# Spare matmuls on TensorE at the head of two attentions

## The chip, the cores and the metric

The kernel runs on the 8 cores of one Trainium2 chip. Two cores share one sequence of the batch of four; each of them computes everything that both need and then only its own half of the queries in the second attention and in the last feed-forward stage. No core waits for another one. The metric is the device time of one execution in microseconds (us), that of the slowest core. TensorE's clock shows two levels here, 1.2 and 2.4 GHz, which the profile writes as a granted clock of 0.50 and 1.00; a value between them is a mean over a stretch.

Engine names are those of the profile: PE is TensorE's matmul, PEld its weight load, DVE is VectorE, ACT is ScalarE, POOL is GpSimd, SP is SyncE, whose queue issues most of the DMAs.

## The reference, cut to what matters

```
x = x + 0.5 * ffn0(layernorm(x))         # routed low-rank experts, top 1 of 8
x = x + attention0(layernorm(x))         # 32 query heads of 16, one key/value head
x = x + 0.5 * ffn0(layernorm(x))
x = x + 0.5 * ffn1(layernorm(x))         # dense layer and 4 low-rank experts, softmax gate
x = x + attention1(layernorm(x))         # 32 heads of 16, each with its own keys and values
x = x + 0.5 * ffn1(layernorm(x))

# either attention:
scores = q @ k.T * scale + slope[head] * (key position - query position)   # causal
attn   = softmax(scores)                 # over the keys
out    = (attn @ v) @ Wo
```

x is 4 sequences of 512 tokens of 512 numbers in float32. Softmax needs the maximum of every row of scores before the exponentials.

## The kernel before, in words

The instructions of each engine stand in one written order, and engines wait for each other by semaphores. An attention cuts its 32 heads into `UNITS` = 8 units of `UH` = 4 heads and passes twice over the scores of each unit.

**The first pass** finds the maxima. `max_scores` (L548, L550) multiplies queries by keys for one group of rows after another, adds the causal mask with one more matmul (the identity as weights, the mask as moving operand), and writes into three PSUM banks, `turning`, in turn; a group waits until DVE has read the group three before it (`item_read`). DVE takes each group's maxima in `maxima` (L1057), then cuts them into three bf16 parts in `split_max` (four small operations, L1068 to L1074). `max_rows` (L560) turns the parts on PE, ACT copies them to `nm_rows` (L835), and a DMA on SP's queue (`load_max`, L1332) puts them under the queries as three more rows of the contraction.

**The second pass** computes the scores with the maxima already subtracted: `scores` (L577 to L588) into `pS`, where each of two buffers is two PSUM banks, of which `Z[0]` is the first; ACT takes the exponentials (L843), and `values` (L601) multiplies them by the values.

In the first attention (`ATT0`, tag `m_`) a unit has 11 groups in the first pass, 5 of which (`half`) stand ahead in the order, and 6 pieces in the second. In the second attention (`ATT1`, tag `h_`) a unit has 6 groups, of which 4 stand ahead, and 4 pieces.

Around **the head of an attention** PE's order is this. The query and key projections run first (L401); ACT and DVE cut each of their results into three bf16 parts (`high`, `middle`, `low`; L795 to L818, L1039 to L1046), and SP's and POOL's queues load them as stacks of queries and keys (L387). For the first attention:

```
for t in range(QT):
    last = pe.transpose(Z[3][...], v_first[...], ...)          # L706
...
max_scores(ATT0, 0, 0, len(ATT0.groups))     # first unit's maxima
max_rows(ATT0, 0)
pe.wait_ge(ones_in, 1)
units(ATT0)
```

In the second attention `max_scores(ATT1, 0, ...)` stands between the projections 5 and 6 of 8, and `max_rows(ATT1, 0)` between 6 and 7. `units` begins with the part of the second unit's maxima that stands ahead, and goes on with the first unit's second pass:

```
max_scores(at, 1, 0, at.half)
for n in range(UNITS):
    scores(at, n, 0)                         # waits for load_max of unit n
    ...
    scores(at, n, 1)
    if ahead: max_scores(at, n + 1, at.half, mid)
```

On DVE's side the order at the head is: the first unit's maxima, its split, then the rest of the projections' cutting (`low` of the fifth projection in the first attention, of the fifth to eighth in the second), and only then the maxima of the second unit. On SP's the first `load_max` stands behind the loads of the first five query stacks.

`keep_busy` (L419) is there already: matmuls of 512 bf16 columns into `Z[3]`, whose result nobody reads, at some places in the feed-forward stages.

Of the kernel before, what the change touches and what calls it, by code (L numbers as in the profile page):

```python
# [31 lines left out]
P = 128  # L32
# [101 lines left out]
def macaron(nc, w, out):  # L134
    ctx = ExitStack()

    def sb(name, shape, dt=F32, c=ctx):
        return c.enter_context(nc.sbuf_tensor(name, shape, dt))
# [7 lines left out]
    def sems(tag, names):  # L146
        return {n: sem(tag + n) for n in names.split()}
# [7 lines left out]
    with ctx:  # L155
# [3 lines left out]
        ident, identb = sb("ident", [P, P]), sb("identb", [P, P], BF16)  # L159
# [94 lines left out]
        Z = [pS[t // 2][:, t % 2, :] for t in range(QT)]  # L254
# [32 lines left out]
        for at in (ATT0, ATT1):  # L287
            s = sems(at.tag, "proj hi_done rest_done mid_done lo_done again_done ready bank_read s_split max_split rows_out max_in slopes_in s_ready exp_done pv_done o_done "
                             "gathered inverted inv_out inv_in norm_done s_norm out_done x_done " + ("s_bias" if at.own_k else "kv_in v_in v_ready v_read"))
# [14 lines left out]
        TURNS = len(turning)  # L304
        EARLY_KEYS = (0, 2)
        EARLY = 2

        def tile_of(t):
            return slice(t * P, (t + 1) * P)
# [4 lines left out]
        def head_items(at):  # L314
            return HEAD1 if at.own_k else HEAD0
# [46 lines left out]
        def item_read(eng, at, item):  # L362

            s = AT[at.tag]
            if item[0] == "M":
                eng.wait_ge(s["rows_out"], item[1] + 1)
            else:
                eng.wait_ge(s["bank_read"], at.max_at[item] + 1)

        def stack_loaded(eng, at, n):  # L370
            eng.wait_ge(AT[at.tag]["slopes_in"], 16)
            eng.wait_ge(AT[at.tag]["loaded"][n % STACKS], (UH + n // STACKS * (UH + 1)) * 16)
            if at.own_k:
                eng.wait_ge(AT[at.tag]["keys_loaded"][n % STACKS], (n // STACKS + 1) * UH * 16)
# [14 lines left out]
        def queries(at, n):  # L389
            return (Qs1 if at.own_k else Qs0)[:, n % STACKS]  # L390
# [4 lines left out]
        with nc.Block() as block:  # L395
            @block.tensor
            def _(pe):
# [17 lines left out]
                def keep_busy(count):  # L415


                    for _ in range(count):
                        pe.matmul(Z[3].rearrange("p (k q) -> p k q", q=P), identb[:],  # L419
                                  identb[:].unsqueeze(1).broadcast_to([P, 512 // P, P]), start=True, stop=True)  # L420

                def turn_rows(tag, t):
# [111 lines left out]
                def max_scores(at, n, lo, hi):  # L534

                    s = AT[at.tag]
                    for g in range(lo, hi):
                        if g == 0:
                            stack_loaded(pe, at, n)
                        item = ("A", n, g)  # L540
                        if at.at[item] >= 3:
                            item_read(pe, at, at.items[at.at[item] - 3])
                        qt, heads = at.groups[g]
                        wide, mask = at.keys(g), causal_own if at.own_k else causal
                        masked = SHARERS * P if at.own_k else P
                        view = turning[at.at[item] % 3][:, 0:len(heads) * wide].rearrange("p (h k) -> p h k", k=wide)
                        for i, j in enumerate(heads):
                            pe.matmul(view[:, i, :], queries(at, n)[0:MAX0, j, tile_of(qt)],  # L548
                                      keys(at, n, j, MAX0, slice(0, wide)), start=i == 0, stop=False)
                        pe.matmul(view[:, :, wide - masked:wide], identb[:],  # L550
                                  mask[:].unsqueeze(1).broadcast_to([P, len(heads), masked]),
                                  start=False, stop=True).then_inc(s["ready"], 1)
# [61 lines left out]
                def units(at):  # L614
                    G, NP, s = len(at.groups), len(at.pieces), AT[at.tag]
                    mid = (at.half + G + 1) // 2
                    max_scores(at, 1, 0, at.half)
                    for n in range(UNITS):
                        ahead, after = n + 1 < UNITS, n + 2 < UNITS
                        two = NP - QT  # L620
                        scores(at, n, 0)
                        if n == 0:
                            pe.wait_ge(s["rest_done"], len(head_items(at)) - 1)
                            if not at.own_k:
                                pe.wait_ge(s["v_read"], 1)
                        scores(at, n, 1)
                        if ahead:
                            max_scores(at, n + 1, at.half, mid)
                        if two:
                            scores(at, n, 2)  # L630
                            if ahead:
                                max_scores(at, n + 1, mid, G)
                            scores(at, n, 3)
                            values(at, n, 0)
                        else:
                            if ahead:
                                max_scores(at, n + 1, mid, G)
                            values(at, n, 0)
                        scores(at, n, 2 + two)
                        if ahead and two:  # L640
                            max_rows(at, n + 1)
                        if not ahead:
                            output(at, 0, range(EARLY))
                        values(at, n, 1)
                        if ahead and not two:
                            max_rows(at, n + 1)
                        scores(at, n, 3 + two)
                        if not ahead:
                            output(at, 1, range(EARLY))
                        if after:  # L650
                            max_scores(at, n + 2, 0, 2)
                        values(at, n, 2)
                        if after:
                            max_scores(at, n + 2, 2, at.half)
                        if not ahead:
                            for t in range(2, at.rows - 1):
                                output(at, t, range(EARLY))
                        values(at, n, 3)

                    pe.wait_ge(s["exp_done"], UNITS * NP)  # L660
                    gather(at, UNITS - 2)
                    for t in range(at.rows):
                        output(at, t, range(EARLY if t < max(2, at.rows - 1) else 0, CHUNKS - 1))
                        if t == 0:
                            gather(at, UNITS - 1)
# [34 lines left out]
                s = AT["m_"]  # L700
# [28 lines left out]
                s = AT["h_"]  # L729
# [783 lines left out]
```

## Time and profile before

| | |
|---|---|
| median of 3 runs | 358.17 us (356.4 to 361.54) |
| the profiled execution | 355.81 us |
| span of its slowest core, core 1 | 353.6 us |
| spans of all cores | 346.4 to 353.6 us |
| busy share on core 1 | PE 84%, DVE 62%, ACT 36%, POOL 26% |
| mean granted clock of the cores | 0.907 to 0.934 |

The trace is that of one execution. A span goes from a core's first to its last instruction. Engines are called busy over whole instructions; matmuls overlap, so that a matmul's own duration is longer than the distance to the next one, and it is that distance which counts in a row of them. A row of the timeline gives start, duration, engine, line, operation, output and inputs, and in brackets the idle time of the engine ahead of it with what ended it. A row of the chain gives start, share of the time and the work that the end of the span hung on. In a row of windows the columns are PE, PEld, DVE, ACT and POOL busy (with instructions), then the granted clock, the DMA share and GB/s.

### The profile page before, as it was taken

To read this page: it belongs to the slowest core of one execution; us is meant where nothing else is said; L and a number is where in the kernel's file an instruction comes from. 1 tells how busy PE (TensorE), PEld (TensorE's weight loads), DVE (VectorE), ACT (ScalarE), POOL (GpSimd) and SP (SyncE) were. 2 spreads that over 40 slices of the span, in tenths; PEclk is the share of its full clock that TensorE was granted. 3 is DMA by queue.
4 is the path that set the end of the run, shared out by engine and by line. 5 is a ranking of instruction groups with operands and counts; after the bars stand their busy time and mean duration, and the time that the engine had idled before them with its cause. 6 is when DMAs were issued, how large, how long until landed. Compare 5 with 4: busy or idle time off the path is not lost.

```text
span 353.6 us, 5358 instructions; the slowest of 8 cores (346.4 to 353.6 us)
## 1 busy us (share of the span) xinstructions
PE 297.6 (84%) x1912; PEld 177.3 (50%) x1912; DVE 220.3 (62%) x631; ACT 125.8 (36%) x220; POOL 91.2 (26%) x168
## 2 busy tenths in 40 slices
PE   1959696989979898898689999999839897979496
PEld 1737672433333233254466667788525453536273
DVE  5798557667785679116979425706666684731852
ACT  1251282445645365620121111216465343451010
POOL 1230000795575547554200000005322220000000
PEclk9979889699998899999899887999978998988789
DMA  7850043107373543510530000103521542200001
GB/s 184 240 160 2 0 134 101 62 8 239 127 252 97 175 113 99 174 51 27 196 69 3 1 15 15 32 0 112 157 67 55 157 145 82 86 24 3 0 0 59
DMA packets 22403, 31.15 MB, mean 88 GB/s; under 512 B 6175, under 2 KB 14396, under 8 KB 22115
## 3 DMA queue, kind: packets, MB, share of 16 engines
q1 hardware_dynamic: 18249, 18.23, 17.6%
q0 software_dynamic: 4128, 12.59, 11.1%
q8 instruction: 15, 0.25, 0.3%
q14 instruction: 11, 0.09, 0.1%
HBM read 15.74 MB, written 4.99 MB: 59 GB/s over the span
## 4 chain that ended last, share of the span: by engine, by line
PE 55%; DVE 28%; DMA 5%; ACT 4%; issue 4%; SPq 3%; ACTq 0%; DVEq 0%
PE Y L401 14%; DVE neg_max L1057 12%; PE S L401 8%; PE Y L601 6%; PE Y L548 5%; PE S L585 3%; PE Y L427 3%; PE S L577 2%; PE S L419 2%; PE Y L550 2%; PE Y L448 2%; DMA x<-in_x 2%; PE Y L471 2%; SPq L387 2%; DMA Qs<-nm_rows 2%
## 5 line engine op out<-in xcount | busy, mean ns | idle before, releaser
L1057 DVE TENSOR_REDUCE neg_max<-Y 128x1 f32<-128x512 f32 (+3 forms) x136 | 81.1, 652 | 37.3 <-PE Y L550 37.1
L843 ACT ACTIVATE probs<-S 128x1024 f32<-128x1024 f32 (+1 forms) x80 | 62.0, 805 | 28.7 <-PE S L579 14.3
L601 PE MATMUL Y<-probs,vv 128*32 128x128 f32 (+5 forms) x512 | 40.6, 392 | 1.3 <-ACT probs L843 0.9
L387 POOL DMA_DIRECT2D Ks<-k_parts x32 | 16.3, 516 | 96.7 <-DVE k_parts L1046 75.1
L548 PE MATMUL Y<-k_all,Qs 102*128 102x128 bf16 (+3 forms) x128 | 30.8, 320 | 4.1 <-DVE neg_max L1057 3.5
L585 PE MATMUL S<-Qs,k_all 105*128 105x512 bf16 x80 | 29.6, 403 | 1.0 <-ACT probs L843 0.7
L427 PE MATMUL Y<-ident,xhat 128*128 128x128 f32 x88 | 14.9, 321 | 17.2 <-DVE xhat L949 17.2
L548 PE MATMUL Y<-Ks,Qs 102*128 102x256 bf16 (+1 forms) x64 | 19.0, 346 | 7.2 <-DVE neg_max L1057 5.7
L550 PE MATMUL Y<-causal,identb 128*128 128x128 bf16 (+2 forms) x88 | 22.9, 260 | 0.0
L427 PEld LDWEIGHTS Y<-ident,xhat 128*128 128x128 f32 x88 | 12.0, 165 | 20.5 <-DVE xhat L949 12.0
L548 PEld LDWEIGHTS Y<-k_all,Qs 102*128 102x128 bf16 x128 | 11.8, 102 | 20.4 <-DVE neg_max L1057 9.8
L577 PE MATMUL S<-Qs,Ks 105*128 105x256 bf16 (+3 forms) x128 | 17.3, 262 | 4.5 <-DMA Qs<-nm_rows 4.5
L585 PEld LDWEIGHTS S<-Qs,k_all 105*128 105x128 bf16 x80 | 8.1, 101 | 24.9 <-ACT probs L843 9.8
L601 PEld LDWEIGHTS Y<-probs,vv 128*32 128x32 f32 x512 | 10.3, 110 | 18.6 <-ACT probs L843 9.3
L835 ACT CAST nm_rows<-Y 48x128 bf16<-48x128 f32 (+1 forms) x16 | 4.1, 257 | 38.6 <-PE Y L560 38.6
L857 ACT COPY o_raw<-Y 128x512 f32<-128x512 f32 (+1 forms) x16 | 7.7, 480 | 28.3 <-PE Y L601 28.3
L958 DVE TENSOR_TENSOR act_low<-Y,act_high 128x512 fp32r<-128x512 f32 x14 | 9.1, 685 | 12.5 <-ACT act_high L752 12.5
L1111 DVE RECIPROCAL den<-S 128x128 f32<-128x128 f32 x6 | 5.7, 951 | 17.7 <-PE S L610 17.7
L752 ACT COPY xT<-Y 128x512 f32<-128x512 f32 x8 | 4.5, 588 | 31.3 <-PE Y L427 31.3
L550 PE MATMUL Y<-causal_own,identb 128*128 128x256 bf16 (+1 forms) x48 | 15.5, 324 | 0.0
L752 ACT CAST act_high<-Y 128x512 fp32r<-128x512 f32 x14 | 7.7, 591 | 21.8 <-PE Y L427 21.7
L935 DVE BATCH_NORM_STATS2 ln_stats<-x 128x6 f32<-128x512 f32 x20 | 13.0, 682 | 3.3 <-DMA x<-in_x 3.2
(231 smaller groups left out, 667.4 us busy)
## 6 DMA issues: line engine op xcount, KB each, us to landing
Qs<-q_parts SPq DMA_DIRECT2D x32, 96.0 KB, 2.1
Ks<-k_parts POOLq DMA_DIRECT2D x32, 96.0 KB, 2.3
Qs<-q_parts SPq DMA_DIRECT2D x32, 48.0 KB, 1.9
x<-in_x SPq DMA_DIRECT2D x4, 256.0 KB, 4.9
w_q<-in_wq SPq DMA_DIRECT2D x1, 1024.0 KB, 10.9
w_o<-in_wo SPq DMA_DIRECT2D x1, 1024.0 KB, 8.6
staged<-in_w_q POOLq DMA_DIRECT2D x2, 512.0 KB, 4.7
staged<-in_w_v POOLq DMA_DIRECT2D x2, 512.0 KB, 5.1
```

Source lines behind the costliest of these rows:

```text
L387: eng.dma_start(stack[0:SLOPE0, n % STACKS, j, :], slots[(n % 2) * UH + j::CH]).then_inc(out_sem, 16)
L401: last = pe.matmul(dst, a, b, start=start and i == 0, stop=stop and i == len(factors) - 1)
L427: last = pe.transpose(Y[t][:, k * P:(k + 1) * P], xhat[:, t, k * P:(k + 1) * P], ident[:])
L548: pe.matmul(view[:, i, :], queries(at, n)[0:MAX0, j, tile_of(qt)], keys(at, n, j, MAX0, slice(0, wide)), start=i == 0, stop=False)
L550: pe.matmul(view[:, :, wide - masked:wide], identb[:], mask[:].unsqueeze(1).broadcast_to([P, len(heads), masked]), start=False, stop=True) ...
L577: pe.matmul(bank[:, b, :], keys(at, n, j, USED, tile_of(kt)), queries(at, n)[:, j, kt * at.width:at.queries], start=b == 0, stop=False)
L585: last = pe.matmul(bank, keys(at, n, 0, USED, tile_of(kt)), queries(at, n)[:, :, tile_of(qt)], start=True, stop=qt != kt)
L601: last = pe.matmul(pO[32 * j:32 * (j + 1), kt * at.width:at.queries], v, probs_for(at, kt, j), start=kt == 0, stop=kt == QT - 1)
L752: act.copy((xT if tag in ("a_", "b_") else act_high)[:, :, tile_of(t)], Y[t][:].rearrange("p (k q) -> p k q", k=KC)).then_inc(s["xt_high"], 1)
L843: act.activation(probs_of(at, kt, members), scores_view(at, i), ACT.Exp, scale=SCORE_SCALE).then_inc(s["exp_done"], 1)
L935: return dve.bn_stats(stats[:, t, :], x_of(tag)[:, t, :])
L1057: dve.tensor_reduce(neg_max[:, qt, heads[0]:heads[0] + m], turning[at.at[item] % 3][:, 0:m * wide].rearrange("p (h k) -> p h k", h=m), AX. ...
```

## The change

A helper `keep_warm` issues spare matmuls of 512 bf16 columns (identity by repeated identity) into `Z[0]`. In the first unit of either attention PE waits for the third projection's rest to be taken out of its bank (`rest_done`), issues 10 of them ahead of the wait for the first stack (`stack_loaded`), and one more ahead of every group of the first unit's maxima; and 10 more stand between the second unit's first maxima and the first unit's second pass. Per attention that is 31 spares in the first (10 + 11 + 10) and 26 in the second (10 + 6 + 10).

```
+        WARM = 10
...
+                def keep_warm(count):
+
+                    for _ in range(count):
+                        pe.matmul(Z[0].rearrange("p (k q) -> p k q", q=P), identb[:],
                                   identb[:].unsqueeze(1).broadcast_to([P, 512 // P, P]), start=True, stop=True)
...
                     for g in range(lo, hi):
                         if g == 0:
+                            if n == 0:
+                                pe.wait_ge(s["rest_done"], 3)
+                                keep_warm(WARM)
                             stack_loaded(pe, at, n)
+                        if n == 0:
+                            keep_warm(1)
                         item = ("A", n, g)
                         if at.at[item] >= 3:
                             item_read(pe, at, at.items[at.at[item] - 3])
...
                     max_scores(at, 1, 0, at.half)
+                    keep_warm(WARM)
                     for n in range(UNITS):
```

## Rows read from the trace of the kernel before

**Rows 1.** Spans and mean granted clock of the cores.
```profile
core 1: 353.6 us, clock 0.907
...
core 3: 346.4 us, clock 0.934
```

**Rows 2.** The page's chain that ended last, share of the span by engine.
```profile
PE 55%; DVE 28%; DMA 5%; ACT 4%; issue 4%; SPq 3%; ACTq 0%; DVEq 0%
```

**Rows 3.** Chain of waits, core 1, head of the first attention: start us, us, what.
```profile
53.79 0.34 PE S L706 x4
...
54.72 6.14 DVE neg_max L1057 x11
...
66.60 1.28 PE S L585 x3
...
70.82 1.29 DVE neg_max L1057 x2
```

**Rows 4.** Timeline of PE, core 1, first attention, from its first maxima.
```profile
54.07 0.40 PE L548 MATMUL Y<-k_all,Qs 102*128 102x128 bf16 x4
...
61.79 0.24 PE L560 MATMUL Y<-identb,nm_parts 128*48 128x128 bf16 x1 [2.22 <-DVE nm_parts L1074]
...
64.55 0.50 PE L548 MATMUL Y<-k_all,Qs 102*128 102x384 bf16 x1 [0.47 <-DVE neg_max L1057]
...
65.54 0.63 PE L585 MATMUL S<-Qs,k_all 105*128 105x512 bf16 x1
...
69.06 0.40 PE L585 MATMUL S<-Qs,k_all 105*128 105x512 bf16 x1
```

**Rows 5.** Timeline of DVE, SP's queue and ACT in the same stretch.
```profile
54.72 6.13 DVE L1057 TENSOR_REDUCE neg_max<-Y 128x4 f32<-128x512 f32 x11 [2.54 <-PE Y L550]
...
62.34 12.94 SPq L1332 DMA_DIRECT2D Qs<-nm_rows  x2
...
67.07 1.94 ACT L843 ACTIVATE probs<-S 128x1024 f32<-128x1024 f32 x2 [3.33 <-PE S L585]
...
68.35 1.63 DVE L1057 TENSOR_REDUCE neg_max<-Y 128x1 f32<-128x384 f32 x3 [1.74 <-PE Y L550]
```

**Rows 6.** Windows, core 1: busy times, then granted clock, DMA share, GB/s.
```profile
59.60:61.70 2.10, 0.00 (x0) 0.00 (x0) 1.96 (x8) 0.00 (x0) 0.00 (x0) 1.00 0.00 0
62.30:69.00 6.70, 6.23 (x24) 2.59 (x22) 4.21 (x9) 3.19 (x5) 4.71 (x8) 0.50 0.26 81
...
260.30:267.00 6.70, 4.04 (x22) 2.46 (x26) 4.21 (x8) 3.57 (x7) 0.00 (x0) 0.50 0.04 11
```

**Rows 7.** Chain of waits, core 1: existing spares (L419) at full and at half clock.
```profile
190.38 1.73 PE S L419 x8
...
336.20 1.71 PE S L419 x4
```

**Rows 8.** Timeline of PE, core 1, second attention.
```profile
248.37 0.38 PE L548 MATMUL Y<-Ks,Qs 102*128 102x256 bf16 x2 [1.25 <-DMA Qs<-q_parts]
...
249.75 0.39 PE L548 MATMUL Y<-Ks,Qs 102*128 102x512 bf16 x1
...
262.96 0.61 PE L548 MATMUL Y<-Ks,Qs 102*128 102x512 bf16 x1 [5.72 <-DVE neg_max L1057]
...
263.57 0.63 PE L577 MATMUL S<-Qs,Ks 105*128 105x256 bf16 x2
```

**Rows 9.** Chain of waits, core 1, second attention.
```profile
249.00 1.90 DVE neg_max L1057 x3
...
251.45 2.78 PE S L401 x12
...
254.42 0.26 ACT nm_rows L835
...
266.38 1.34 DVE neg_max L1057 x2
...
276.52 2.39 DMA Qs<-nm_rows
```

More of the change, by code:

```diff
@@ L306, in macaron @@
         EARLY = 2
+        WARM = 10
         def tile_of(t):
@@ L419, in keep_busy, with keep_warm @@
                         pe.matmul(Z[3].rearrange("p (k q) -> p k q", q=P), identb[:],
+                                  identb[:].unsqueeze(1).broadcast_to([P, 512 // P, P]), start=True, stop=True)
+                def keep_warm(count):
+                    for _ in range(count):
+                        pe.matmul(Z[0].rearrange("p (k q) -> p k q", q=P), identb[:],
                                   identb[:].unsqueeze(1).broadcast_to([P, 512 // P, P]), start=True, stop=True)
@@ L538, in max_scores @@
                         if g == 0:
+                            if n == 0:
+                                pe.wait_ge(s["rest_done"], 3)
+                                keep_warm(WARM)
                             stack_loaded(pe, at, n)
+                        if n == 0:
+                            keep_warm(1)
                         item = ("A", n, g)
@@ L617, in units @@
                     max_scores(at, 1, 0, at.half)
+                    keep_warm(WARM)
                     for n in range(UNITS):
```

## The prediction

> **What bounds the kernel now.** I read the spans first [rows 1]: the cores differ by 7 us in one execution although all run the same program, and the lower a core's mean granted clock, the longer it takes; core 1, with 0.907, is the slowest, and every row below is from it. The share of the chain by engine [rows 2] puts 55% on PE and 28% on DVE, and DMA with 5% is nowhere near. For this change one stretch in either attention matters, and there the chain and the timeline have to be read side by side.
>
> At the head of the first attention the chain runs through PE without a hole: the transposes of the values at 53.79, then at once the first unit's maxima, then eleven reductions on DVE, 6.14 us [rows 3]. PE's row at 54.07 carries no idle bracket [rows 4]: the stack had landed, and PE waits for nothing there. DVE does wait, 2.54 us, and for PE [rows 5]. The wait that a reader expects "at the head" stands elsewhere: 2.22 us ahead of 61.79 for DVE's split, and 0.47 us ahead of 64.55 for a bank [rows 4]. The windows show what follows: in the gap the clock is still granted in full (1.00, the 2.4 GHz level), and from 62.30 to 69.00 it is 0.50, the 1.2 GHz level [rows 6]. The first unit's second pass starts at 65.54 in it. ACT has then waited 3.33 us for PE and DVE waits 1.74 us for PE [rows 5]: PE sets the pace exactly where ten of the spares are put.
>
> At the head of the second attention PE does wait, 1.25 us for a DMA of queries [rows 8]. A second hole of 5.72 us, ahead of 262.96, belongs to DVE and ACT, which cut the last projections [rows 8]; behind it the clock is at 0.50 until 267.00 [rows 6], and the second pass starts in that at 263.57 [rows 8].
>
> **The change, part by part.** *Price of one spare.* It has the shape of the spares that the kernel already runs: 8 in 1.73 us, 0.216 each at full clock, 4 in 1.71 us, 0.43 each at half clock [rows 7].
>
> *Ten and one ahead of the first maxima, first attention.* They stand behind the transposes and ahead of the first real matmul, at full clock: 11 x 0.216 = 2.38 us. Nothing covers them, since PE had no wait there [rows 4]; DVE starts 2.38 us later [rows 5], and its eleven reductions are the chain [rows 3]. The added wait for `rest_done` costs nothing, because DVE is through with the first four projections when its 2.54 us of idleness begin; behind it in PE's order stands only this attention. The other ten, one before each later group, lie beside DVE: a group of 512 columns with a mask of 128 needs 0.27 us of PE at the spares' rate, with its spare 0.49, against 6.13 / 11 = 0.56 us of DVE per group [rows 5], with three banks between them. Were DVE faster than that, each would cost its 0.2.
>
> *Ten ahead of the first unit's second pass, first attention.* The question is at which clock they run. The spares between the groups fill PE until DVE's last bank is free, but the gap of 2.22 us behind it stays: it is DVE's last reductions and split. Behind it PE at full clock would only finish the three groups with a free bank sooner and wait longer for the fourth, since DVE starts that unit's reductions after its cutting whatever PE does. So PE is idle for more of that stretch than before, and I take the clock to be low when the spares begin. Before, it was low until 69.00, 4.45 us after unbroken work had begun at 64.55; 0.99 us of that work stood ahead of the second pass at 65.54 [rows 4]. That leaves 3.46 us: eight spares at 0.43 and two at 0.216, 3.87 us, all on PE's path. In return the second pass and the three groups behind it, 3.52 us at half clock before (65.54 to 69.06, [rows 4]), take half, 1.76 less. Net 2.11. Bounds: all ten at full clock with that gain kept, 2.16 - 1.76 = +0.40; all ten at half clock and no gain, 4.30. I take the value between, since the row nearest to it is the return of the clock in this very stretch. The maxima's DMA is no cover: it is issued at 62.34 [rows 5] and such a load took 2.39 us [rows 9], so it landed before 65.54.
>
> *Head of the second attention.* Eleven spares, 2.38 us, against 1.25 us of waiting: PE starts 1.13 later. The first three groups have free banks and gain two more spares, 0.43, where the fourth started 1.38 us behind the first [rows 8] and their 2816 columns alone take 1.19 at that rate, so 0.19 is slack; DVE's pace, 1.90 / 3 = 0.63 per group [rows 9], against 0.55 for PE with its spare gives some of that back. I take 1.4 in all. That reaches the end: the projection behind the groups, at 251.45, and the turned maxima stand in PE's order, ACT resumes its cutting only behind them, at 254.42 [rows 9], and that leads to 262.96. Between 1.1 and 1.8.
>
> *Ten ahead of its second pass.* The hole of 5.72 us is not filled, because spares go with the first unit's groups alone, and PE at that time stands in the second unit's. So the clock is low again. It was low until 267.00, 4.04 us after the work began at 262.96, 0.61 of them ahead of 263.57: 3.43 us, again eight at 0.43 and two at 0.216, 3.87 us. Gain: 263.57 to 267.00 at half clock, 3.43 us, becomes half, 1.7. Net 2.17; bounds 2.16 - 1.7 = +0.46 and 4.30. DVE's next reductions, at 266.38 on the chain [rows 9], wait for it, and through ACT and SP's queue the load at 276.52.
>
> *What is late next.* SP and POOL get no new work; the loads of later stacks move with PE. In neither attention does the chain turn to something that stood still meanwhile, so I let the delays through.
>
> Sum: 2.38 + 2.11 + 1.4 + 2.17 = 8.06. Against the profiled execution, 355.81 with a span of 353.6, that is 363.9; the median of the runs, 358.17, lies 2.4 above the profiled one, and on it the forecast is **366.3 us**.
>
> The Trainium skill (TensorE: Matmul & The Clock Gate, section "Back-to-back issue gap") puts a sustained stream with 512 columns at about 131 ns per matmul. By it, as an estimate, the eleven spares of the first head would be 1.44 and the second head about 0.3, and the sum 6.0. The rows have 0.216 for the same instruction in a row of eight, and I keep to them [rows 7].
>
> **The rivals.** *The clock holds* (not slower by what can be told). Place: the gaps of 2.22 and 5.72 us; it decides if the clock is still 1.00 when the second pass's spares begin. Then both second passes pay 0.40 and 0.46, and the sum is 2.38 + 0.40 + 1.4 + 0.46 = 4.6: 362.8, 1.3% above before. For it speaks that PE is denser ahead of the gap; against it that the gap of 2.22 us was followed by half clock [rows 6] and stays, and that the other one has no spares at all. The Trainium skill (the same page, section "Loop structure matters more than you think") says that copies by DVE between bursts leave PE warm, where a long wait for a DMA cools it. By that rule this rival would win, 362.8; the trace disagrees, for the gap behind which the clock fell is one of DVE's.
>
> *The second passes have slack* (not slower). If ACT and DVE were busy elsewhere when the second pass starts, its spares would be free and the clock's gain kept: 2.38 - 1.76 + 1.4 - 1.7 = +0.3, 358.5. It decides where DVE's idle time before 68.35 is zero; the rows have 1.74, and ACT 3.33 [rows 5].
>
> *The clock comes back too late.* All twenty at half clock, the scores as slow as before: 2.38 + 4.30 + 1.4 + 4.30 = 12.4, 370.6. That needs the clock to return 1 us later than in either stretch of before.
>
> **How the numbers follow.** A difference of 2%, 7.2 us here, is about what a measurement of this kernel can tell from no change. Forecast 0.68, clock held 0.16, slack 0.05, late clock 0.11. The forecast's own range is 363.5 to 369: the clock's return may move by 1 us in either pass, the second head by 0.3, and the median of a few runs by about 1.5, and some four fifths of it lie above 365.3. Over all cases 361 to 370.5 leaves out the slack and the end of the late clock. Slower by over 2%: 0.68 x 0.8 + 0.10 = 0.64. Faster by over 2% would need 7 us where no case gains any: 0.03. Within 2%: 0.33.
>
> **What would show it.** In the changed trace: ten or eleven spares in a block ahead of the first maxima, and DVE's idle time before its first reduction in the first attention longer by 2.4; PE without a wait for the stack in the second. The granted clock at 0.50 when the second blocks of ten begin, these spares 0.43 apart at first and 0.216 at the end; the scores behind them at full clock; DVE's wait for the second pass longer than 1.74. The forecast is wrong if the clock stays at 1.00 through the gaps (then a lower sum), if DVE's reductions in the heads get slower, or if the chain shows a DMA or POOL ahead of PE where it showed PE.

## The result, and the profile after

The changed kernel is slower: 370.05 us, median of 5 runs (366.4 to 388.19), against 358.17, a ratio of 1.0318, 95% interval [1.027, 1.0367]. Timed again beside the last experiments it gave 1.0259 [1.0192, 1.0326]. The forecast was 366.3, its range 361.0 to 370.5, its sign "slower by over 2%"; 370.05 lies 0.45 under the upper end.

A run's time is that of its slowest core, so with runs that differ by some us it can't resolve a term of one. I use a second figure beside the ratio, the **mean span of a core**: the spans of all cores in all timed runs of a kernel, averaged. Cores with a mean granted clock under 0.885 are left out, since several cores at once fall into that now and then, whatever the kernel. The kernel before has 352.4, 353.1 and 353.0 us in the three sessions; the changed one 362.1 in the last, 9.1 us more, with a standard error of 0.5.

The profiled run took 371.82 us, with a span of 369.6. Spans and mean granted clock of two of its cores, the slowest and the fastest (of before: [rows 1]):

```profile
core 2: 358.4 us, clock 0.931
...
core 7: 369.6 us, clock 0.906
```

The page's chain that ended last, share of the span by engine:

```profile
PE 58%; DVE 26%; DMA 6%; ACT 4%; issue 4%; SPq 2%; ACTq 0%; DVEq 0%
```

PE's share has grown from 55% [rows 2]. The chain of waits of core 7 (start us, us, what) at the head of the first attention says with what:

```profile
53.94 2.48 PE S L426 x11
...
56.90 6.15 DVE neg_max L1070 x11
...
67.94 4.07 PE S L426 x10
...
80.25 3.90 DMA Qs<-nm_rows
84.20 0.39 PE S L597
```

L426 is the new spare. Both blocks stand on the chain whole. The eleven cost 2.48, the ten behind them 4.07, near the 4.3 that ten cost at half clock [rows 7]. The third thing is not a spare: a load of turned maxima, 3.90 us, that PE reaches in the next unit before it has landed; PE's own wait for it is 0.41 us (at 84.20 below).

Timeline of PE on core 7, the rows that answer to [rows 4] and [rows 8] (start, us, line, operation, and in brackets the idle time before it and who ended it):

```profile
53.87 2.55 PE L426 MATMUL S<-identb 128*128 128x512 bf16 x11
...
63.97 0.24 PE L572 MATMUL Y<-identb,nm_parts 128*48 128x128 bf16 x1 [2.22 <-DVE nm_parts L1087]
...
66.73 0.50 PE L560 MATMUL Y<-k_all,Qs 102*128 102x384 bf16 x1 [0.86 <-DVE neg_max L1070]
...
67.73 4.28 PE L426 MATMUL S<-identb 128*128 128x512 bf16 x10
...
79.64 0.24 PE L572 MATMUL Y<-identb,nm_parts 128*48 128x128 bf16 x1 [2.19 <-DVE nm_parts L1087]
...
84.20 0.39 PE L597 MATMUL S<-Qs,k_all 105*128 105x512 bf16 x1 [0.41 <-DMA Qs<-nm_rows]
...
256.46 2.55 PE L426 MATMUL S<-identb 128*128 128x512 bf16 x11
...
273.79 0.61 PE L560 MATMUL Y<-Ks,Qs 102*128 102x512 bf16 x1 [5.72 <-DVE neg_max L1070]
274.40 4.47 PE L426 MATMUL S<-identb 128*128 128x512 bf16 x10
```

The holes of 2.22 and 5.72 us are there to the hundredth, behind all the spares that were meant to keep PE from cooling. PE no longer waits at the second head (1.25 us in [rows 8]). The windows of core 7 (stretch, its length, busy us and instructions of PE, PEld, DVE, ACT and POOL, then granted clock, DMA share, GB/s) show what the holes did:

```profile
63.20:64.90 1.70, 0.93 (x9) 0.70 (x10) 1.32 (x6) 0.50 (x2) 0.00 (x0) 0.99 0.00 0
65.00:71.70 6.70, 5.84 (x19) 2.15 (x17) 3.42 (x6) 0.90 (x2) 5.23 (x8) 0.50 0.25 81
71.80:80.00 8.20, 6.01 (x38) 2.30 (x40) 6.09 (x10) 3.59 (x5) 7.75 (x14) 1.00 0.00 0
...
273.10:279.90 6.80, 6.11 (x20) 2.76 (x21) 2.42 (x5) 0.00 (x0) 0.00 (x0) 0.50 0.01 2
```

The clock is at its 1.2 GHz level from 65.0 to 71.7 and from 273.1 to 279.9, as it was in [rows 6], 2.7 us later than before in the first attention. On this core nine of the ten spares run at half clock in the first attention and all ten in the second. The second pass behind them runs at full clock in the first attention; in the second its first 1.2 us are still at half. Over the cores, 9 or 10 of the ten are at half clock in the first attention; in the second it is 5 or 6 on four cores and 10 on the other four. VectorE's rows there hold the surprise; under them GpSimd's:

```profile
56.90 6.14 DVE L1070 TENSOR_REDUCE neg_max<-Y 128x4 f32<-128x512 f32 x11 [3.67 <-PE Y L562]
63.07 0.18 DVE L1081 CAST nm_parts<-neg_max 128x16 bf16<-128x16 f32 x1
...
73.36 3.45 DVE L1070 TENSOR_REDUCE neg_max<-Y 128x1 f32<-128x384 f32 x6 [4.55 <-PE Y L562]
76.84 0.70 DVE L1081 CAST nm_parts<-neg_max 128x16 bf16<-128x16 f32 x1
77.57 0.63 DVE L1083 TENSOR_TENSOR nm_rest<-neg_max,nm_parts 128x16 f32<-128x16 f32 x1
78.24 0.66 DVE L1085 CAST nm_parts<-nm_rest 128x16 bf16<-128x16 f32 x1
78.93 0.65 DVE L1087 TENSOR_TENSOR nm_parts<-nm_rest,nm_parts 128x16 bf16<-128x16 f32 x1
```

```profile
69.69 5.50 POOL L1307 TENSOR_TENSOR w_o_low<-w_o,w_o_high 128x256 fp32r<-128x256 f32 x8
75.26 1.43 POOL L1252 CAST cut_high<-staged 128x256 fp32r<-128x256 f32 x4
76.77 2.77 POOL L1256 TENSOR_TENSOR cut_low<-staged,cut_high 128x256 fp32r<-128x256 f32 x4
```

DVE's idle time before its second reductions rose from 1.74 [rows 5] to 4.55. Then the split of unit 1's maxima, four instructions on 16 elements a partition, takes 0.63 to 0.70 us each, where the same cast of unit 0 took 0.18. A subtraction of GpSimd takes 2.77 / 4 = 0.69: each small instruction of DVE lasts as long as the big one beside it. The split of unit 1, busy time of the four instructions averaged over the cores, is 1.61 us before and 2.39 after.

**Lengths of stages**, means over the eight cores of one profile each, cut at instructions that both kernels have. "Turned" is PE's matmul that turns a unit's split maxima.

| stage | before | after | after, second profile |
|---|---|---|---|
| values' transposes to first maxima | 0.35 | 2.73 | 2.73 |
| first reduction to first score matmul | 10.83 | 15.04 | 15.04 |
| first score to unit 1 turned | 8.44 | 7.70 | 7.71 |
| unit 1 turned to unit 2 turned | 10.46 | 11.19 | 11.32 |
| unit 2 turned to unit 7 turned | 57.66 | 56.61 | 56.04 |
| between the attentions | 75.93 | 78.98 | 78.80 |
| second attention: first maxima to unit 0 turned | 5.79 | 6.14 | 6.14 |
| unit 0 turned to first score matmul | 9.42 | 13.20 | 13.55 |
| first score to unit 1 turned | 5.30 | 3.87 | 4.04 |

"Between the attentions" runs from the addition of the input to the second attention's first maxima, so PE's later start there is in it. Single cores differ much in the longer stages: unit 2 to unit 7 takes 57.1 to 58.3 us before and 54.5 to 58.4 after.

### The profile page after: what moved, and what is told of

Same layout as the page of the kernel before. It is cut to its first block, busy times and chain, and to the rows that moved or that the text cites. A ratio compares the mean times of both kernels' runs of the same rounds, so it can differ in the third digit from the quotient of the medians.

```text
span 369.6 us, 5473 instructions; the slowest of 8 cores (358.4 to 369.6 us)
## 1 busy us (share of the span) xinstructions
PE 311.0 (84%) x1969; PEld 184.4 (50%) x1969; DVE 220.9 (60%) x631; ACT 125.7 (34%) x220; POOL 90.1 (24%) x168
## 3 DMA queue, kind: packets, MB, share of 16 engines
q0 software_dynamic: 4128, 12.59, 10.2%
## 4 chain that ended last, share of the span: by engine, by line
PE 58%; DVE 26%; DMA 6%; ACT 4%; issue 4%; SPq 2%; ACTq 0%; DVEq 0%
PE Y L402 15%; DVE neg_max L1070 11%; PE S L402 10%; DMA Qs<-nm_rows 5%; PE Y L613 4%; PE S L426 4%; PE Y L560 4%; PE Y L434 3%; PE S L597 3%; PE S L420 3%; PE S L589 2%; PE Y L562 2%; PE Y L478 2%; PE Y L455 2%; DVE ln_stats L948 2%
## 5 line engine op out<-in xcount | busy, mean ns | idle before, releaser
L613 PE MATMUL Y<-probs,vv 128*32 128x128 f32 (+5 forms) x512 | 41.4, 402 | 1.6 <-ACT probs L856 1.3
L597 PE MATMUL S<-Qs,k_all 105*128 105x512 bf16 x80 | 30.4, 416 | 3.1 <-DMA Qs<-nm_rows 2.6
L560 PE MATMUL Y<-k_all,Qs 102*128 102x128 bf16 (+3 forms) x128 | 29.2, 305 | 3.5 <-DVE neg_max L1070 3.3
L434 PEld LDWEIGHTS Y<-ident,xhat 128*128 128x128 f32 x88 | 12.4, 169 | 20.6 <-DVE xhat L962 11.3
L562 PE MATMUL Y<-causal,identb 128*128 128x128 bf16 (+2 forms) x88 | 21.9, 249 | 0.0
L589 PE MATMUL S<-Qs,Ks 105*128 105x256 bf16 (+3 forms) x128 | 15.3, 242 | 5.3 <-DMA Qs<-nm_rows 5.3
L426 PE MATMUL S<-identb 128*128 128x512 bf16 x57 | 19.5, 465 | 0.0
```

What stands on the lines that cost most here:

```text
L426: pe.matmul(Z[0].rearrange("p (k q) -> p k q", q=P), identb[:], identb[:].unsqueeze(1).broadcast_to([P, 512 // P, P]), start=True, stop=True)
L434: last = pe.transpose(Y[t][:, k * P:(k + 1) * P], xhat[:, t, k * P:(k + 1) * P], ident[:])
L562: pe.matmul(view[:, :, wide - masked:wide], identb[:], mask[:].unsqueeze(1).broadcast_to([P, len(heads), masked]), start=False, stop=True) ...
L589: pe.matmul(bank[:, b, :], keys(at, n, j, USED, tile_of(kt)), queries(at, n)[:, j, kt * at.width:at.queries], start=b == 0, stop=False)
L597: last = pe.matmul(bank, keys(at, n, 0, USED, tile_of(kt)), queries(at, n)[:, :, tile_of(qt)], start=True, stop=qt != kt)
L613: last = pe.matmul(pO[32 * j:32 * (j + 1), kt * at.width:at.queries], v, probs_for(at, kt, j), start=kt == 0, stop=kt == QT - 1)
```

## The experiments

Ratios are to the kernel before in the same session with 95% intervals; "mean" is the difference of the mean span of a core, with its standard error.

| kernel | ratio | mean, us |
|---|---|---|
| 1: single spares only | 0.9987 [0.9935, 1.0038] | +0.4 (0.3) |
| 2: blocks at the heads only | 1.0129 [1.0078, 1.0181] | +3.3 (0.3) |
| 3: blocks ahead of the second passes only | 1.0105 [1.0037, 1.0173] | +4.8 (0.5) |
| 4: spares in the real gaps | 0.9991 [0.995, 1.0033] | +0.1 (0.4) |
| 5: the change, GpSimd later | 1.0258 [1.0169, 1.0346] | +8.4 (0.5) |
| 6: GpSimd paced, no spares | 1.0033 [0.9955, 1.0112] | +1.3 (0.4) |
| 7: gaps and pacing | 0.9961 [0.9884, 1.0038] | -1.2 (0.4) |
| 8: gaps and GpSimd in another order | 0.9975 [0.9935, 1.0015] | -1.2 (0.3) |
| 9: that order, no spares | 1.0067 [1.0028, 1.0105] | +1.6 (0.3) |
| 10: the second attention's gap only | 0.9957 [0.9914, 1.0001] | -2.3 (0.3) |
| 11: the change again | 1.0259 [1.0192, 1.0326] | +9.1 (0.5) |

**The change in its three parts (1 to 3).** The theory is the forecast: the blocks stand on PE's path, and the gaps stay. Its rivals: the single spares hold the clock; the second passes have slack.

The wait for `rest_done` stays in all three.

```diff
 # 1: of the change only this stays
+                        if n == 0:
+                            keep_warm(1)
 # 2: only this
+                                pe.wait_ge(s["rest_done"], 3)
+                                keep_warm(WARM)
 # 3: only this, ahead of the first unit's second pass
+                    keep_warm(WARM)
```

> Only the single spares ahead of the first unit's groups stay, the three blocks of ten are gone. Theory (a spare costs what PE's order makes it cost; the clock is not held): one spare of 0.22 us ahead of the first maxima of the first attention, some 0.3 us at the second head, the clock low behind the same two gaps; 0.5 to 1 us slower than before, which is within what can be told. Rival (single spares keep the clock up through the gaps): the first unit's second pass at full clock in both attentions, 2 to 3.5 us faster than before.

> Only the blocks of ten ahead of the first maxima stay. Theory: 10 x 0.216 = 2.16 us in the first attention and 2.16 less the 1.25 us of waiting = 0.9 in the second, 3.1 us slower, and nothing else of the two heads changes. Rival (a loss that any denser TensorE brings, by a lower clock in the stages behind): a loss well above 3.1 us, spread over the feed-forward stages.

> Only the blocks of ten ahead of the first unit's second pass stay. Theory: about 3.9 us of spares each, less the gain of a second pass at full clock, 1.4 to 1.8 us each: 2.1 and 2.4 us, and up to 1.1 us more in the first attention where the split of the second unit's maxima now falls beside POOL's subtractions; 4.2 to 5.7 us slower. Rival (the second pass has slack): 0 to 1 us slower.

The singles cost nothing that the ratio can tell, and do not hold the clock through the gap: in kernel 1 the clock falls behind the same gap, on core 4 in this window.

```profile
63.00:69.50 6.50, 5.48 (x21) 2.29 (x19) 4.33 (x8) 2.89 (x4) 4.97 (x8) 0.51 0.26 84
```

The heads cost +2.17 us in the first attention (to the first maxima), and their mean, +3.3, leaves about 1.1 for the second; I had written 3.1. The passes cost +2.56 in the first attention (first reduction to unit 1 turned, 19.27 to 21.83) and +2.0 in the second, and the mean is +4.8. Both rivals fall. The three means make 0.4 + 3.3 + 4.8 = 8.5, against 9.1 for the change: within their errors the parts add up. Stage by stage they do not quite: the block ahead of the first attention's second pass costs 2.56 alone and 3.47 in the change (15.04 + 7.70 against 10.83 + 8.44). Alone, the first part of that is 14.70 - 10.83 = 3.87, with 7 to 10 of the ten spares at half clock.

**Spares where PE really waits (4, 10).** If an idle TensorE is what drops the clock, spares belong in the holes of 2.22 and 5.72 us, and nowhere else. The edit is to the kernel before; 4 also has 6 spares ahead of the fourth group of the second unit in the first attention, where PE waited 0.47 us [rows 4]. The wait for `rest_done` stays.

```diff
+                        if n == 1 and g == 3:
+                            keep_warm(HOLE[at.tag])    # 4: 6 and 25, 10: 0 and 25
...
+                keep_warm(WARM)    # 4 alone, ahead of the turning of unit 0's maxima
```

> Spares in the waits themselves and nowhere else: 10 between the first unit's last maxima and the turning of them (first attention), 6 and 25 ahead of the fourth group of the second unit's maxima (first and second attention), where TensorE waited 0.5 to 1.4 us and 5.7 us. Theory: the clock stays at 1.00 through both heads, the second pass runs at full clock, nothing of the spares lies on the path: 3 to 4 us faster than before. Rival (DVE, ACT and the DMA of the maxima carry the head, and a fast TensorE only waits longer): within 1 us of before, though the clock is at 1.00.

> The kernel before with 25 spares in one place, ahead of the fourth group of unit 1's maxima in the second attention, where TensorE waits for VectorE anyway and no subtraction of GpSimd runs. Theory (a spare is free in a real gap and what it buys is the held clock): from the turned maxima of unit 0 to those of unit 1 12.85 us against 14.72, and the mean span of a core 1.5 to 1.9 us under that of before, ratio 0.994 to 0.997. Rival (the held clock is given back by a low stretch later in that attention): the same local gain, no change of the span, ratio 1.000.

In the second attention it does what it should. Kernel 10, core 0, PE's timeline and the window behind it:

```profile
259.01 5.56 PE L427 MATMUL S<-identb 128*128 128x512 bf16 x25
264.92 0.39 PE L560 MATMUL Y<-Ks,Qs 102*128 102x512 bf16 x1 [0.35 <-DVE neg_max L1069]
```

```profile
265.20:269.00 3.80, 3.47 (x40) 1.94 (x38) 3.42 (x9) 1.73 (x2) 0.00 (x0) 1.00 0.00 0
```

25 spares, 5.56 us, fill the 5.72 of before, PE still waits 0.35 for DVE, and the second pass finds the clock at 1.00. From unit 0 turned to unit 1 turned it is 12.85 us against 14.72, and the mean is 2.3 us lower: the gain reaches the end. The ratio, 0.9957, is at the edge of what its interval can tell.

In the first attention kernel 4 held the clock as well on five of its cores (2, 3, 4, 6 and 7), and still gained nothing. Core 4: its window, then DVE's split of unit 1, then GpSimd:

```profile
64.50:72.00 7.50, 6.01 (x36) 2.22 (x34) 7.12 (x13) 3.56 (x4) 7.41 (x12) 1.00 0.24 70
```

```profile
70.11 0.65 DVE L1081 CAST nm_parts<-neg_max 128x16 bf16<-128x16 f32 x1
...
72.15 0.66 DVE L1087 TENSOR_TENSOR nm_parts<-nm_rest,nm_parts 128x16 bf16<-128x16 f32 x1
```

```profile
67.25 5.51 POOL L1307 TENSOR_TENSOR w_o_low<-w_o,w_o_high 128x256 fp32r<-128x256 f32 x8
```

The maxima of unit 1 are reduced 2 us sooner, and so their split falls whole into GpSimd's eight subtractions; unit 1 is turned only 0.7 us sooner after the first score, and the stage behind it is 1.4 longer (means of cores 2 to 7). My forecast of 3 to 4 us for this kernel was wrong there: it had the clock and not GpSimd. That does not account for all of it: the two stages make 0.7 us, and the mean of kernel 4 lies 2.4 above that of kernel 10, which has the same gain in the second attention; the rest stays open. On cores 0 and 1 the granted clock was 0.81 through long stretches (on core 1 in each of the 10 us from 60, 90, 110, 150 and 180), a value that holds there and is no mean of the two levels; that is why these cores are left out here.

**Is it GpSimd? (5)** The changed kernel, with GpSimd held back until unit 1's maxima are turned.

```diff
                 load_half(0)
+                pool.wait_ge(AT["m_"]["rows_out"], 2)
                 pool.wait_ge(got_raw0[2], 16)
```

> The changed kernel with one edit: GpSimd, after it has asked for its first staged half, waits until the maxima of unit 1 of the first attention are turned and copied, and only then cuts w_o0 (the eight subtractions of 0.69 us that in the changed kernel lie from 69.69 to 75.19 us and the four of w_q at 76.77). Theory (the second pass of the first attention gave back 0.74 us instead of 1.76 because VectorE's four split instructions fell beside GpSimd's subtractions and took 0.63 to 0.70 us each instead of about 0.2): the split of unit 1 shrinks from 2.7 to about 0.9 us, the stretch from the first score matmul to the turned maxima of unit 1 from 7.70 to 5.9 us, and the whole kernel is 1 to 3 us faster than the changed one, a ratio of about 1.026 to the kernel before. Rival A (the split is slow of itself, or by ScalarE's exponentials): it stays at 2.7 us and the stretch at 7.7, ratio 1.032. Rival B (the w_o cut is late for its users): the stretch shrinks, but the first attention's end moves by more than 2 us and the ratio is 1.032 or more.

Core 3, DVE and then GpSimd:

```profile
77.69 0.19 DVE L1081 CAST nm_parts<-neg_max 128x16 bf16<-128x16 f32 x1
...
78.34 0.20 DVE L1087 TENSOR_TENSOR nm_parts<-nm_rest,nm_parts 128x16 bf16<-128x16 f32 x1
```

```profile
79.24 2.27 POOL L1303 CAST w_o_high<-w_o 128x512 fp32r<-128x512 f32 x4 [11.42 <-ACT nm_rows L848]
```

With no subtraction beside it the split of unit 1 takes 0.74 us in all, and the stage from the first score to unit 1 turned 5.99 against 7.70 in the changed kernel; the next goes from 11.19 to 10.36. So the split's length is GpSimd's doing, shown; rival A falls, and with a ratio of 1.0258 B too. Of the 2.5 us so won the whole kernel kept 0.7 (+9.1 to +8.4, with errors of 0.5 each, so that it can't be told from none); the stage between the attentions has 80.2 us here, the changed kernel 79.0.

**Keeping GpSimd off every split (6, 7).** One half of a weight per unit, and only after that unit's maxima are turned; 6 without spares, 7 with those of kernel 4.

```diff
+                    if i + 3 <= UNITS:
+                        pool.wait_ge(AT["m_"]["rows_out"], i + 3)
                     pool.wait_ge(got_staged, (i + 1) * 16)
```

> The kernel before with GpSimd's pacing alone and no spare matmul: GpSimd waits until unit 1's maxima are turned before it cuts w_o0, and ahead of each later half until the next unit's maxima are turned. It is the control for the kernel that has both. Theory (the split beside subtractions costs VectorE 0.85 to 1.85 us in units 1 to 3 of the first attention): the stretch from the first score matmul to the turned maxima of unit 1 goes from 8.44 to about 7.5 us, the next from 10.46 to about 9.8, the whole kernel 0.5 to 3 us faster (ratio 0.992 to 0.999). Rival (GpSimd's halves become late for the second weights or for the gathers between the attentions): the stretch from the gather of the first attention to the first maxima of the second grows by over 1 us and the ratio is 1.002 or more.

> Spares in the two gaps that drop the clock, and no others (ten ahead of the turning of unit 0's maxima in the first attention; 6 in the first attention and 25 in the second ahead of the fourth group of unit 1's maxima), together with GpSimd's pacing of the control. Theory (the gain of the held clock in the first attention was given back to the split beside GpSimd): the stretch from the first score matmul to the turned maxima of unit 1 is about 6.0 us against 8.44 before, the next about 10.0 against 10.46, second attention 1.9 us shorter from the turning of unit 0 to that of unit 1; with 2.4 + 0.5 + 1.9 = 4.8 us the ratio is 0.985 to 0.99. Rival A (the second passes are not on the path that ends the kernel: the middle stage takes the gain back): local gains as said, ratio 0.996 to 1.002. Rival B (pacing costs later): ratio over 1.002.

All eight splits now take 0.74 or 0.75 us (8.97 in sum before, 5.95 here), and the first attention of kernel 7 has its gains: on six of its cores 5.9 us from first score to unit 1 turned and 10.04 for the next; the other five units take 2.2 us less. But the stage between the attentions is 82.1 us in kernel 6 and 83.4 in kernel 7. Core 0's waits of PE there (us in total, times, longest), in kernel 7 and then in the kernel before:

```profile
PE Y L435 <- DVE xhat L962: 7.5, 4, 3.7
```

```profile
PE Y L427 <- DVE xhat L949: 2.7, 2, 2.3
```

GpSimd's list had slipped: its last subtractions start at 174.47 on core 3 of kernel 7 and at 161.28 before, and there DVE normalises for the next projections. The loss has moved to another place where the same two engines run side by side. Both forecasts of time missed: 1.0033 for kernel 6 against 0.992 to 0.999, where its rival of late halves holds, and 0.9961 for kernel 7 against 0.985 to 0.99, where rival A's number holds, that the middle stage takes the gain back.

**GpSimd in another order (8, 9, 0).** Kernel 8 starts GpSimd late, but cuts `w_o0` in quarters while it waits for staged halves, so that its list ends in time; 9 is its control. Kernel 0 is the kernel before, profiled once more.

```diff
+                pool.wait_ge(AT["m_"]["rows_out"], 2)
                 for i in range(len(HALVES)):
                     split_half(i)
+                    if i < KC:
...
-HALVES = [("w_q1", 0), ("w_v1", 0), ("w_q1", 1), ("w_v1", 1), ("w_o1", 0), ("w_k1", 0), ("w_o1", 1), ("w_k1", 1),
+HALVES = [("w_q1", 0), ("w_q1", 1), ("w_o1", 0), ("w_o1", 1), ("w_v1", 0), ("w_v1", 1), ("w_k1", 0), ("w_k1", 1),
```

> Spares in the real gaps alone (10 ahead of the turning of unit 0's maxima in the first attention, 6 and 25 ahead of the fourth group of unit 1's maxima in the first and the second), and GpSimd's list put in another order: it begins its subtractions only once unit 1's maxima are turned, and cuts w_o0 in four quarters of about 2 us while it waits for the next staged halves, so that its last half ends near 165 us as before, and not at 177 to 182 us as in the paced kernels, where it fell beside the normalisation between the attentions. Theory (the paced kernels gave their gain of 4 to 5 us back between the attentions, because GpSimd ran late by 15 us): from the first score matmul to the turned maxima of unit 1 5.9 us (8.44 before), the stage between the attentions 75 to 79 us as before (82 to 83 in the paced ones), second attention 1.9 us shorter up to the maxima of unit 1; ratio 0.982 to 0.990, mean span of a core 348 us against 352.4 to 353.1. Rival A (that stage is long for the clock alone, which falls there after a long held stretch): it stays at 82 us and the ratio at 0.996. Rival B (the new order of halves makes a consumer late): ratio over 1.0.

> The kernel before with GpSimd's new order alone, no spare matmul: control for the one with both. Theory: first attention 1 to 3 us shorter (from the first score matmul to the turned maxima of unit 1 about 7.5 us, 8.44 before), the stage between the attentions 75 to 79 us; ratio 0.990 to 0.998. Rival (the clock alone makes the middle stage long once the first attention has run at full clock): 82 us there and ratio 1.0.

> The kernel before, unchanged, for a second profile of it: how far the stage between the two attentions (from the addition of the input after the first to the first maxima of the second, 75.93 us in the profile before, 77.3 to 79.0 in all later ones) varies of itself. Theory (the remaining 2 to 3 us of the difference in that stage are the clock's low stretches, which fall where they fall): 76 to 78 us here too. Rival (the spares cost that stage something): 75.9 again within 0.3.

The middle stage of kernel 8 is 77.0 us, of 9 77.8: with GpSimd's list early again the 82 to 83 us are gone, so its lateness made them, and the rival, the clock alone, falls. But the time forecast missed again, 0.9975 against 0.982 to 0.990. The first score to unit 1 turned is 5.89 as expected, then units 3 to 7 take 60.1 us instead of 57.7. In part that is GpSimd's pieces, which now fall on the splits of other units (that of unit 3 took 1.92 us, 1.44 before); but the splits of these five units are only 0.8 us longer in sum (5.46 to 6.25), and the rest stays open. The new order alone costs 1.6 us in the mean (1.0067, where 0.990 to 0.998 was forecast), and the spares in the gaps win 2.8 over it (8 against 9), 2.5 over the paced control (7 against 6).

In the second profile of before the middle stage took 78.5 us, not 75.9, a little over the 76 to 78 that I gave; its rival, 75.9 again, falls. Four cores of that profile have a mean granted clock of 0.85; the other four alone have 78.7. That stage has three or more lengths, by the clock's low stretches that happen to fall in it. The windows over the whole of it, with the granted clock third from the end: kernel before, core 3; its second profile, core 3; the changed kernel, cores 2 and 7.

```profile
168.12:242.19 74.07, 69.03 (x379) 53.52 (x380) 46.59 (x193) 18.02 (x45) 8.19 (x16) 0.98 0.19 56
```

```profile
167.98:246.95 78.97, 73.81 (x380) 55.63 (x381) 46.62 (x193) 18.23 (x45) 8.21 (x17) 0.91 0.18 52
```

```profile
173.45:248.41 74.96, 71.23 (x390) 54.48 (x391) 46.64 (x193) 19.02 (x46) 9.09 (x18) 0.98 0.20 58
```

```profile
179.02:258.84 79.82, 76.07 (x390) 56.90 (x391) 46.63 (x193) 19.13 (x46) 9.07 (x18) 0.91 0.20 55
```

At the same granted clock the change makes this stage 0.9 us longer (74.96 - 74.07, 79.82 - 78.97; one core of each kernel at either clock). The second head's spares stand at its end, where PE starts later, so I put it down to them; the other 4.9 us between the lines go with the clock, in either kernel.

**The change again (11).**

> The changed kernel, unchanged, once more beside the others, for the mean span of a core and the length of the stage between the attentions (78.98 us in its profile, 75.93 and 78.52 in two profiles of before). Theory (its four local terms, 2.38 + 3.47 + 1.45 + 2.35 = 9.65 us, are the whole difference, and the middle stage varies by where the clock's low stretches fall): the mean span of a core is 9 to 11 us over that of before and the middle stage 76 to 80 us. Rival (the spares also lengthen the middle stage by 3 us): over 12 us, and 79 to 80 us on nearly all cores again.

The mean is +9.1, and the stages repeat to 0.3 us or so (table above). The theory holds, with 9.1 in its 9 to 11 us. The middle stage is 78.80, under the 79 of the rival, though five of its cores are near 79.8. Whether spares make the longer patterns likelier can't be said from two profiles of each kernel.

## Why the prediction was right, and where it missed

The verdict held, and so did its ground: the blocks stand on PE's path, and the gaps stay. One of the four terms was mis-sized, one fitted with its parts off, and one cost was not in the sum. The measured 370.05 is as near to the 370.6 of the late clock as can be told and 3.75 from the forecast; the mean span, 9.1 longer, is nearer to the forecast's 8.06 than to the 12.4 of that rival.

- **Head of the first attention**: forecast 2.38, measured 2.73 - 0.35 = 2.38. There was no wait to hide in, and the price of [rows 7] held: eleven in 2.48, 0.226 each. DVE's idle time ahead of its first reduction grew by 1.9 in the mean over the cores (2.61 to 4.50), not by the 2.4 of the sign. The 131 ns of the Trainium skill (TensorE: Matmul & The Clock Gate, section "Back-to-back issue gap") would have made it 1.44, as an estimate, and the trace disagrees.
- **Its second pass**: forecast 2.11, measured (15.04 - 10.83) + (7.70 - 8.44) = 4.21 - 0.74 = 3.47. This is the step that failed, in both its numbers. I had eight spares at half clock and two at full; 9 or 10 were at half. On core 7 the clock came back 4.97 us after unbroken work had begun (66.73 to 71.70), where I had carried over 4.45 from the kernel before, and the stage up to the first score grew by 4.21 instead of 3.87. The larger miss: I gave the second pass its whole 1.76 back. It got 0.74: the split of unit 1, beside GpSimd's subtractions, grew by 0.78 (1.61 to 2.39). I had written that SP and POOL get no new work, which was true, and took it that they don't matter; now DVE's split fell beside GpSimd's work. Kernel 5 shows the size: without GpSimd beside it, the stage is 5.99, a gain of 2.45.
- **Unit 2**, not in the sum: +0.73 from unit 1 turned to unit 2 turned. The chain shows the load of unit 1's maxima there, 3.90 us, landing at 84.15, with PE behind it; such a load took 2.39 in [rows 9]. PE waits for it 0.32 to 1.61 us on seven of the eight cores, 0.65 in the mean over all eight; in the kernel before no core has a wait of over 0.3 us there. GpSimd's three transfers of 512 KB each, issued from 79.84 on, stand beside it. In kernel 5, where GpSimd is elsewhere, none has one either, and the stage is 10.36. That the transfers slowed it was not tried by itself.
- **Head of the second attention**: forecast 1.4; 0.35 to unit 0 turned, and 0.9 in the stage ahead at the same granted clock, 1.25; the 0.9 rests on one pair of cores at either clock. PE's wait of 1.25 us there covered half of the eleven or a little more.
- **Its second pass**: forecast 2.17, measured 3.78 - 1.43 = 2.35, and 4.13 - 1.26 = 2.87 in the second profile. That it came near is in part luck: eight spares at half clock and two at full is what no core shows. It was 5 or 6 on four cores and 10 on four, and in the second profile 5 on one and 10 on seven, by where in the hole of 5.72 us the clock fell (2.1 to 5.2 us behind its start in the first profile).

Together 2.38 + 3.47 + 0.73 + 1.25 + 2.35 = 10.2; the remaining units of the first attention took 1.05 less (57.66 to 56.61, at a mean granted clock of 0.99 against 0.97), which leaves 9.1, and the mean span shows 9.1. That is 1.1 more than the sum of 8.06. That the two meet to the tenth is luck: the two profiles' own mean spans differ by 13.2 us, and the other 4.1, half of it between the attentions, stands in stages that vary with the clock. The median of the first comparison is 11.9 over the one before, in the repeat 8.9 (358.51 to 367.38); a median of slowest cores holds the middle stage's lengths as well, and the two intervals overlap.

Of the rivals, "the clock holds" is out: half clock behind the gap of 2.22 us, on all eight cores. The Trainium skill (TensorE: Matmul & The Clock Gate, section "Loop structure matters more than you think") has a copy by DVE between bursts not break PE's warmth, in a loop whose next matmuls follow immediately. Here they did not follow at once, since PE waited 2.22 us for DVE, so the prediction stretched that rule when it gave it to this rival. "The second passes have slack" is out by kernel 3. "The clock comes back too late" had a true half: the spares cost 4.21 of its 4.30, but the scores behind them, in the first attention, were at full clock, or within 0.9 us of it.

## What to carry to other kernels

In this kernel spare matmuls were free where TensorE waits, and they shortened the kernel only in a hole that the timeline shows with an idle bracket: the same instruction cost 9 us outside the holes and won 2.3 us in one of them. Before counting a gain on an engine's path, look at what the new time lays beside it: the split gained by a faster TensorE was given back to GpSimd's subtractions, and when those were moved, the loss moved to the next place where both engines run. And judge terms of a few us by stages and by the spans of all cores, not by the slowest core of a run.

## What the runs showed of the hardware

A small instruction of DVE beside GpSimd's subtractions lasts as long as one of these: 0.63 to 0.70 us for 16 elements a partition, 0.17 to 0.22 with GpSimd idle or away. The Trainium skill (SBUF — State Buffer, section "Who interferes with whom") has this as a lock on a port pair that DVE and GpSimd share, which the first to issue holds for its whole instruction: DVE's casts can enter modes that take it, and DVE's operations with two inputs in SBUF contend with GpSimd's instructions that read SBUF. The trace agrees, 0.66 against 2.77 / 4 = 0.69. In eight units the split's excess over 0.74 us sums to 3.0 us (8.97 - 5.95).

Around the unfilled holes of 2.22 and 5.72 us the clock was at half on all eight cores when the work behind them ran, with spares ahead of them or without. With 25 spares in the second hole it stayed at full on all eight cores of kernel 10; with ten in the first hole and six behind, on five of the eight of kernel 8.

The clock did not always wait for the first hole. On three of the eight cores of the kernel before (4, 6 and 7) it was at half already ahead of that hole, among the first unit's maxima, where PE waits a little for DVE between groups. The same befell the other three cores of kernel 8, and there, with spares in the hole, it was back after 3.4 us. With a spare ahead of every group no core fell there: none of the eight in kernel 1, and none in the two profiles of the change. Core 4 of the kernel before, ahead of its hole from 59.85 to 61.81, and core 1 of kernel 8, whose spares run from 59.63 to 63.32:

```profile
58.70:59.80 1.10, 1.10 (x4) 0.13 (x2) 1.10 (x3) 0.00 (x0) 0.00 (x0) 0.50 0.62 170
```

```profile
59.10:62.50 3.40, 3.38 (x9) 1.30 (x10) 3.21 (x9) 0.00 (x0) 0.00 (x0) 0.50 0.16 50
```
